# A two-branch recurrence: r's product splits the new state into two terms, and wide products replace most filler matmuls

**Profiler page.** One profiled execution on the slowest core, in us unless ns is written; L12 is line 12 of the kernel. 1 busy time (PEld: TensorE's weight loads), 2 busy tenths in 40 slices (PEclk: granted clock), 3 DMA queues, 4 the chain that ended last, 5 costly groups with the idle time before them and its releaser, 6 DMA issues.

```text
span 2086.9 us, 49942 instructions
## 1 busy us (share of the span) xinstructions
PE 1829.2 (88%) x14389; PEld 1628.6 (78%) x14390; DVE 1274.4 (61%) x4624; ACT 888.3 (43%) x2899; POOL 626.7 (30%) x661
## 2 busy tenths in 40 slices
PE   4789999999999999369999999688888988888896
PEld 2467999999997777239999998577777787787786
DVE  4344444454454434888888888344444677777776
ACT  2212444444442211415666665344444555455553
POOL 0065000000006400016677773000000555555551
PEclk9889999999999975669999999899999999999997
DMA  9611011111001100401111112444444211111111
GB/s 375 239 44 39 23 36 35 35 39 41 30 26 47 30 0 0 158 8 48 47 49 52 51 49 87 159 143 141 148 149 145 56 39 39 38 40 40 38 40 54
DMA packets 153497, 149.29 MB, mean 72 GB/s; under 512 B 16931, under 2 KB 134374, under 8 KB 153062
## 3 DMA queue, kind: packets, MB, share of 16 engines
q1 hardware_dynamic: 130820, 100.98, 14.6%
q0 software_dynamic: 21760, 46.18, 7.5%
q10 hardware_dynamic: 866, 1.51, 0.2%
HBM read 70.95 MB, written 77.66 MB: 71 GB/s over the span
## 4 chain that ended last, share of the span: by engine, by line
PE 67%; DMA 11%; DVE 10%; issue 8%; ACT 3%; POOL 1%; DVEq 1%; ACTq 0%; POOLq 0%; SPq 0%
DMA rows_g<-ys_dram,slot 10%; PE ps_y L735 8%; PE ps_up L1042 5%; PE ps_t L940 5%; PE ps_y L793 4%; PE ps_up L784 4%; PE ps_t L1053 4%; PE ps_up L916 3%; PE ps_y L929 3%; PE ps_t L753 3%; PE ps_t L751 3%; PE ps_rec L750 3%; PE ps_rec L748 3%; PE ps_rec L884 2%; PE ps_rec L1020 2%
## 5 line engine op out<-in xcount | busy, mean ns | idle before, releaser
L479 POOL DMA_INDIRECT rows_g<-ys_dram,slot x256 | 242.5, 947 | 531.1 <-DMA ys_dram<-slots_y 347.7
L623 ACT ACTIVATE probs<-ps_up,negmax 128x256 f32<-128x256 f32 x512 | 240.6, 483 | 324.5 <-DVE negmax L1447 324.5
L469 POOL DMA_INDIRECT xs_dram<-xn_tok,slot x256 | 250.6, 979 | 315.7 <-DVE slot L1349 217.0
L940 PE MATMUL ps_t<-v_sb,probsT 128*128 128x64 f32 x2048 | 262.7, 272 | 1.9 <-DVE ctx_sb L1430 1.4
L940 PEld LDWEIGHTS ps_t<-v_sb,probsT 128*128 128x128 f32 x2048 | 254.5, 196 | 4.1 <-issue 4.0
L735 PE MATMUL ps_y<-zeros 128*128 128x512 bf16 x752 | 219.4, 381 | 0.0
L1206 DVE SCALAR_TENSOR_TENSOR mixn<-ps_rec,cols_sb,th_r 128x16 f32<-128x16 f32 x256 | 59.9, 234 | 243.8 <-PE ps_rec L750 142.0
L1447 DVE TENSOR_REDUCE negmax<-ps_up 128x2 f32<-128x512 f32 x256 | 164.8, 685 | 32.1 <-PE ps_up L916 32.1
L916 PE MATMUL ps_up<-kT,qT 64*128 64x256 f32 x1536 | 128.8, 301 | 58.8 <-DVE kT L1403 58.1
L929 PE MATMUL ps_y<-misc,probs 128*128 128x128 f32 x1024 | 165.0, 285 | 0.6 <-ACT probs L623 0.5
L916 PEld LDWEIGHTS ps_up<-kT,qT 64*128 64x128 f32 x1536 | 102.7, 191 | 79.5 <-issue 61.0
(11 more groups left out here) (241 smaller groups left out, 4394.8 us busy)
## 6 DMA issues: line engine op xcount, KB each, us to landing
xs_dram<-zeros SPq DMA_DIRECT2D x52, 512.0 KB, 5.6
slots_x<-xs_dram SPq DMA_DIRECT2D x88, 256.0 KB, 3.0
ys_dram<-slots_y SPq DMA_DIRECT2D x84, 256.0 KB, 2.5
slots_x<-xs_dram SPq DMA_DIRECT2D x41, 128.0 KB, 2.1
ys_dram<-slots_y SPq DMA_DIRECT2D x40, 128.0 KB, 1.8
gate<-w_gate SPq DMA_DIRECT2D x1, 5120.0 KB, 20.7
down<-w_down SPq DMA_DIRECT2D x1, 5120.0 KB, 15.3
w_sb<-w POOLq DMA_DIRECT2D x16, 256.0 KB, 4.6
```

The lines of the kernel that those rows point to most:

```text
L469: nc.gpsimd.indirect_dma_start(xs_dram, bass.IndirectOffsetOnAxis(ap=slot[:, n, k:k + 1], axis=0), xn_tok[:, n, :], None).then_inc(scatter ...
L479: nc.gpsimd.indirect_dma_start(rows_g[:, i % 16, :], None, ys_dram, bass.IndirectOffsetOnAxis(ap=slot[:, i // TOPK1, i % TOPK1:i % TOPK1 + ...
L623: nc.scalar.activation(probs[:, a, i, :], ps_s[a][:, T * i:T * i + T], ACT.Exp, bias=negmax[:, a, i:i + 1], accum_out=sums[:, j % 4, i, a: ...
L940: last = nc.tensor.matmul(ps_ctx[:, P * i + HD * a:P * i + HD * a + HD], probsT[:, a, kc, P * i:P * i + P], v_sb[:, j % 2, kc, HD * a:HD * ...
```

**Old kernel.**

| what | value |
|---|---|
| time, median of three runs | 2086.27 us (2078.58 to 2091.38) |
| the profiled execution's own time, and its span | 2088.69 us, 2086.9 us |
| PE busy, PEld busy | 1829.2 us (88%), 1628.6 us (78%) |
| DVE busy, ACT busy, POOL busy | 1274.4 us (61%), 888.3 us (43%), 626.7 us (30%) |
| state updates (line 1221), first and last start | 119.3 and 755.4 us, 256 of them |
| first load of an expert unit's rows (line 360), start | 193.4 us |
| filler matmuls (line 735) | 752, 219.4 us busy |
| granted TensorE clock, 120 to 756 us | 1.00 in every 20 us stretch looked at |

**Computes.**

```python
def step(carry, inp):                       # T = 256 steps, batch B = 16
    h_ssm, h_rnn = carry                    # (16, 64) and (16, 128)
    bxt, dxt, gxt, iht = inp
    h_ssm = silu(h_ssm @ A.T + bxt)
    y_ssm = h_ssm @ Cw.T + Cb + dxt
    hh = h_rnn @ W_hh.T + b_hh
    i_r, i_z, i_n = split(iht, 3)
    h_r, h_z, h_n = split(hh, 3)
    r = sigmoid(i_r + h_r)
    z = sigmoid(i_z + h_z)
    n = tanh(i_n + r * h_n)
    h_rnn = (1.0 - z) * n + z * h_rnn
    y_rnn = h_rnn @ proj_w.T + proj_b
    return (h_ssm, h_rnn), gxt[:, :1] * y_ssm + gxt[:, 1:2] * y_rnn
...
# layer 0: x = x + scan(step)(layernorm(x)) * silu(moe0(layernorm(x)))   8 experts, top 2
# layer 1: x = x + attention(layernorm(x)) * silu(moe1(layernorm(x)))    160 experts, top 8
```

**Modification.** The state is never needed whole for r: with th_z = tanh(z/2), zg = (th_z + 1) * old state and nn = (th_z - 1) * candidate, the new state is 0.5 * zg - nn. The product for r is therefore made as two products into one bank, the first with 0.5 * whr on zg, the second with -whr on nn; the two scaled matrices are made once. v shares r's bank, so that one tanh takes both, and z gets a bank of its own with its identity product behind n's. On VectorE the product 1 - z goes away, and the update of the other state moves ahead of `sumn`. The products of z, of v and of zg run over 128 columns instead of 16: their 16 input columns are read eight times, and only the first 16 result columns are used. All fillers go from the steps that carry expert work; a bare step keeps one of 512 and one of 256 columns, in place of six of 512.

```diff
@@ -217,7 +218,7 @@
         ps_y = ctx.enter_context(nc.psum_tensor("ps_y", [P, 2, 512], F32))
         ps_t = [bank("ps_t0"), bank("ps_t1")]
 
-        ps_r, ps_n, ps_zv, ps_rows = ps_rec[0], ps_rec[1], ps_t[0], ps_t[1]
+        ps_rv, ps_n, ps_z, ps_rows = ps_rec[0], ps_rec[1], ps_t[0], ps_t[1]
 
         ps_qk, ps_v, ps_s, ps_ctx, ps_o = ps_rec[0], ps_rec[1], ps_up, ps_t[0], ps_t[1]
 
...
@@ -338,6 +342,10 @@
         pair_dram = nc.dram_tensor("pair_dram", (4 * P,), U8, kind="Internal").ap()
         par_dram = nc.dram_tensor("par_dram", (4 * P,), F32, kind="Internal").ap()
 
+        def r_and_v(n):
+
+            return ps_rv[:, 0:256].rearrange("p (k c) -> p k c", k=2)[:, :, 0:n]
+
         block = ctx.enter_context(nc.Block())
 
         @block.sync
...
@@ -518,10 +526,9 @@
 
             def step(t):
                 act.wait_ge(r_done, t + 1)
-                nc.scalar.activation(th_r[:, :], ps_r[:, 0:16], ACT.Tanh, scale=0.5).then_inc(thr_ready, 1)
-                act.wait_ge(zv_done, t + 1)
-                nc.scalar.activation(th_zv[:, :, :].rearrange("p k b -> p (k b)"), ps_zv[:, 0:32], ACT.Tanh,
-                                     scale=0.5).then_inc(thzv_ready, 1)
+                nc.scalar.activation(th_rv[:, :, :], r_and_v(16), ACT.Tanh, scale=0.5).then_inc(thrv_ready, 1)
+                act.wait_ge(z_done, t + 1)
+                nc.scalar.activation(th_z[:, :], ps_z[:, 0:16], ACT.Tanh, scale=0.5).then_inc(thz_ready, 1)
                 act.wait_ge(sumn_ready, t + 1)
                 nc.scalar.activation(cand[:, :], sumn[:, :], ACT.Tanh, scale=0.5).then_inc(cand_ready, 1)
 
...
@@ -729,42 +736,49 @@
             nc.tensor.matmul(ps_rec[0][:, :], ones, scr[:, 1024:1536], start=True, stop=True).then_inc(ranks_ready, 1)
             warm_b = zeros[:, :].bitcast(BF16)
 
-            def keep_warm(n):
+            def keep_warm(n, width=512):
 
                 for _ in range(n):
-                    nc.tensor.matmul(ps_y[:, 1, :], warm_b[:, 0:P], warm_b[:, 0:512], start=True, stop=True)
-
-            def input_r(t):
-
-                nc.tensor.matmul(ps_r[:, 0:16], ident, gin[:, 0, :, t], start=True, stop=False, skip_group_check=True)
-
-            def input_zv(t):
-                nc.tensor.matmul(ps_zv[:, 0:32], ident, gin[:, 1:3, :, t], start=True, stop=False,
+                    nc.tensor.matmul(ps_y[:, 1, 0:width], warm_b[:, 0:P], warm_b[:, 0:width], start=True, stop=True)
+
+            def eightfold(col):
+
+                return col.unsqueeze(1).to_broadcast([P, 8, 16])
+
+            def input_rv(t):
+                nc.tensor.matmul(r_and_v(16), ident, gin[:, 0:3:2, :, t % T], start=True, stop=False,
                                  skip_group_check=True)
+                nc.tensor.matmul(ps_rv[:, 128:256], aT, eightfold(hist_s[:, :, t]), start=False, stop=True,
+                                 skip_group_check=True)
+
+            def input_zg():
+                nc.tensor.matmul(ps_rv[:, 0:128], whr_zg[:, :], eightfold(zg[:, :]), start=False, stop=False,
+                                 skip_group_check=True).then_inc(zg_used, 1)
 
             def step(t, early=None, late=None):
 
+                pe.wait_ge(nn_ready, t + 1)
+                nc.tensor.matmul(ps_rv[:, 0:16], whr_nn[:, :], nn[:, :], start=False, stop=True,
+                                 skip_group_check=True).then_inc(r_done, 1)
                 pe.wait_ge(rnn_ready, t + 1)
-                nc.tensor.matmul(ps_r[:, 0:16], whr, hist_g[:, :, t], start=False, stop=True,
-                                 skip_group_check=True).then_inc(r_done, 1)
                 nc.tensor.matmul(ps_n[:, 0:16], whn, hist_g[:, :, t], start=True, stop=True).then_inc(n_done, 1)
-                nc.tensor.matmul(ps_zv[:, 0:16], whz, hist_g[:, :, t], start=False, stop=False, skip_group_check=True)
-                pe.wait_ge(ssm_ready, t + 1)
-                nc.tensor.matmul(ps_zv[:, 16:32], aT, hist_s[:, :, t], start=False, stop=True,
-                                 skip_group_check=True).then_inc(zv_done, 1)
+                nc.tensor.matmul(ps_z[:, 0:16], ident, gin[:, 1, :, t], start=True, stop=False,
+                                 skip_group_check=True)
+                nc.tensor.matmul(ps_z[:, 0:128], whz, eightfold(hist_g[:, :, t]), start=False, stop=True,
+                                 skip_group_check=True).then_inc(z_done, 1)
                 if early:
                     early()
-                keep_warm(4 if early is None else 1)
-
-                pe.wait_ge(thr_ready, t + 1)
-                input_r((t + 1) % T)
+                else:
+                    keep_warm(1)
+                    keep_warm(1, 256)
+
+                pe.wait_ge(thrv_ready, t + 1)
+                pe.wait_ge(ssm_ready, t + 2)
+                input_rv(t + 1)
                 if late:
                     late()
-                else:
-                    keep_warm(2)
-                pe.wait_ge(thzv_ready, t + 1)
-                pe.wait_ge(ssm_ready, t + 2)
-                input_zv((t + 1) % T)
+                pe.wait_ge(zg_ready, t + 2)
+                input_zg()
 
             def turn_rows(g):
                 pe.wait_ge(x0_in, 16 * (g + 1))
...
@@ -812,8 +826,10 @@
             pe.wait_ge(gin_dve, 2 * NG)
             pe.wait_ge(rnn_ready, 1)
             pe.wait_ge(zeros_ready, 1)
-            input_r(0)
-            input_zv(0)
+            pe.wait_ge(ssm_ready, 1)
+            pe.wait_ge(zg_ready, 1)
+            input_rv(0)
+            input_zg()
             keep_warm(16)
             with pe.Fori(0, STEPS_BEFORE // 4) as u:
                 for j in range(4):
...
@@ -1119,6 +1135,8 @@
 
             dve.wait_ge(consts_loaded, 16 * 7)
             chain(V.tensor_scalar(halfw[:, :], halfw[:, :], 0.5, None, ALU.mult))
+            chain(V.tensor_scalar(whr_zg[:, :], whr, 0.5, None, ALU.mult))
+            chain(V.tensor_scalar(whr_nn[:, :], whr, -1.0, None, ALU.mult))
             chain(V.tensor_tensor(gin_bias[:, 0:2], cols_sb[:, 0:2], cols_sb[:, 3:5], ALU.add))
             chain(V.tensor_copy(gin_bias[:, 2:3], cols_sb[:, 6:7]))
             V.scalar_tensor_tensor(out=gin_bias[:, 3:4], in0=cols_sb[:, 2:3], scalar=2.0, in1=cols_sb[:, 5:6],
...
@@ -1196,31 +1214,33 @@
             dve.wait_ge(slots0_ready, 1)
 
             V.memset(hist_s[:, :, 0], 0.0).then_inc(ssm_ready, 1)
+            V.memset(zg[:, :], 0.0).then_inc(zg_ready, 1)
+            V.memset(nn[:, :], 0.0).then_inc(nn_ready, 1)
             V.memset(hist_g[:, :, 0], 0.0).then_inc(rnn_ready, 1)
             dve.sem_inc(y0_out, 1)
 
             def step(t):
 
                 dve.wait_ge(n_done, t + 1)
-                dve.wait_ge(thr_ready, t + 1)
-                V.scalar_tensor_tensor(out=mixn[:, :], in0=ps_n[:, 0:16], scalar=cols_sb[:, 5:6], in1=th_r[:, :],
+                dve.wait_ge(thrv_ready, t + 1)
+                V.scalar_tensor_tensor(out=mixn[:, :], in0=ps_n[:, 0:16], scalar=cols_sb[:, 5:6], in1=th_rv[:, 0, :],
                                        op0=ALU.add, op1=ALU.mult).then_inc(dve_step, 1)
                 V.tensor_tensor(pren[:, :], ps_n[:, 0:16], gin[:, 3, :, t], ALU.add).then_inc(dve_step, 1)
-                dve.wait_ge(dve_step, t * 5 + 2)
+                V.scalar_tensor_tensor(out=hist_s[:, :, t + 1], in0=th_rv[:, 1, :], scalar=1.0,
+                                       in1=ps_rv[:, 128:144], op0=ALU.add, op1=ALU.mult).then_inc(ssm_ready, 1)
+                dve.wait_ge(dve_step, t * 2 + 2)
                 V.tensor_tensor(sumn[:, :], mixn[:, :], pren[:, :], ALU.add).then_inc(sumn_ready, 1)
-                dve.wait_ge(thzv_ready, t + 1)
-                V.tensor_scalar(omz[:, :], th_zv[:, 0, :], -1.0, 1.0, ALU.mult, ALU.add).then_inc(dve_step, 1)
-                V.scalar_tensor_tensor(out=zg[:, :], in0=th_zv[:, 0, :], scalar=1.0, in1=hist_g[:, :, t],
-                                       op0=ALU.add, op1=ALU.mult).then_inc(dve_step, 1)
-                V.scalar_tensor_tensor(out=hist_s[:, :, t + 1], in0=th_zv[:, 1, :], scalar=1.0,
-                                       in1=ps_zv[:, 16:32], op0=ALU.add, op1=ALU.mult).then_inc(ssm_ready, 1)
+                dve.wait_ge(thz_ready, t + 1)
+                dve.wait_ge(rnn_ready, t + 1)
+                V.scalar_tensor_tensor(out=zg[:, :], in0=th_z[:, :], scalar=1.0, in1=hist_g[:, :, t],
+                                       op0=ALU.add, op1=ALU.mult).then_inc(zg_ready, 1)
                 dve.wait_ge(cand_ready, t + 1)
-                dve.wait_ge(dve_step, t * 5 + 3)
-                V.tensor_tensor(newn[:, :], omz[:, :], cand[:, :], ALU.mult).then_inc(dve_step, 1)
-                dve.wait_ge(dve_step, t * 5 + 5)
-                V.scalar_tensor_tensor(out=hist_g[:, :, t + 1], in0=zg[:, :], scalar=0.5, in1=newn[:, :],
-                                       op0=ALU.mult, op1=ALU.add).then_inc(rnn_ready, 1)
-                dve.wait_ge(rnn_ready, t + 2)
```

(25 more changed lines are left out.)

**Outcome.** Run time went up by 2.6%.

The changed kernel takes 2143.01 us (median of ten runs, 2133.26 to 2145.6) against 2086.49 us for the kernel before: a ratio of 1.0263, with a 95% interval of 1.0241 to 1.0284, or about 56 us more. Nearly all of it lies in the recurrence. From the first to the last state update it took 636.1 us before and takes 692.8 us after; from the last update to the end of the span the two differ by 4 us (1331.5 and 1335.5). The granted clock was 1.00 from 120 us to the last update in both (up to 755 and to 809 us), so the difference does not come from the clock.

A forecast was written before the change was run, and what follows sets the result against it. The prediction took bare steps as bound by the state-to-state chain plus filler, expert steps by TensorE's gapless list. 37 us saved less 18 us lost gave about 19 us net: 2067 us, range 2040 to 2092.

The forecast's parts named there:

- The price of a wide pair, 0.26 us: TensorE, three pairs widened to 128 columns: 0.26 us each, from the down product's 0.52 for two such pairs.
- That TensorE's list sets the expert step: 160 expert steps, 2.51 us each: TensorE issues without a gap, so a shorter chain gains nothing there.
- the 0.11 that I had added: Expert steps: one filler removed, one float32 pair added, three pairs widened; +0.11 us a step, 18 us lost over 160.
- That the bare step becomes shorter: 96 bare steps: r waits only for the candidate term and most filler goes; 2.46 to 2.07 us, 37 us saved.
- The way to the other side that I named: Wide pairs cost full 0.26, no loads hidden, bare steps stop at 2.35: +23 us, 2109 us; slower by over 1% 0.15.

**Why the prediction was wrong.**

The forecast was about 19 us less, 2067 us; the kernel became about 56 us slower. The main cause is the way two of the three wide products read their input. The products of z and v stream 128 columns out of the state histories, where neighbouring columns lie 257 float32 elements apart, and each such pair (the two matmuls that a float32 product shows as) holds TensorE for 0.51 us instead of the 0.22 of a 16-column pair. With the histories laid out so that a step's 16 columns lie side by side, and nothing else changed, each such pair took 0.31 us and the kernel after fell from 2143.0 to 2057.0 us; its recurrence fell from 692.8 to 607.8 us, so the spread columns cost 85 us, 55 in the expert steps and 30 in the bare ones. With only those two wide products put into the kernel before, it rose from 2084.3 to 2209.7 us.

The Trainium skill states, on the page "SBUF — State Buffer" in the section "Door 1: The DMA port swizzle (why `[64,N]` ≈ `[32,N]`)", that SBUF has 16-byte cachelines and that "each access that crosses to a new line pays a penalty". The runs here agree in direction, 0.51 us a pair for columns 1028 bytes apart and 0.31 for ones side by side; that the line of memory is the reason was not tested by itself.

Point by point:

- **The price of a wide pair, 0.26 us, was the step that failed.** It was read from the down product of the experts, whose moving columns are packed, and used for all three wide pairs. It was no bad price for `zg`, which is packed too (0.22 measured), but z and v measured 0.51. It was also a mean of two cases that the traces tell apart: a packed wide pair takes 0.30 behind a narrow pair and 0.22 behind a wide one. The trace of before could not show what spread columns cost: at 16 columns a pair behind another narrow one takes 0.22 wherever its columns lie, and packing the histories in the kernel before left its recurrence at 637.1 us against 636.1.
- **That TensorE's list sets the expert step, so a shorter chain gains nothing there, held for the kernel as changed.** The step went from 2.51 to 2.94 us, and from 400 to 600 us only 3 of 68 steps show a wait on TensorE. Of the 0.43, 0.35 went away with the packed histories (2.59). The 0.08 to 0.09 that stayed is near the 0.11 that I had added for the extra pair and the widening, but that is luck. In half of the packed steps from 400 to 600 us (38 of 77) TensorE waits for v's update, and so it does with z and v narrow (2.60 at a granted clock of 1.00); from the distances of the starts I estimate these waits at 0.10 us a step, so that the packed list without them would take about 2.50, no more than before. The forecast had no such wait.
- **That the bare step becomes shorter was right in direction, but the size was off.** I forecast 2.07 us a step and 37 us saved; the kernel after gave 2.34 and 13 us, because v's and z's wide pairs filled TensorE's list in the bare steps too: in a traced step r's input was ready 0.43 us before its product started. With packed histories the bare step is 2.03 and the saving 43 us, so the chain of the new order was priced well.
- **The way to the other side that I named was not the one that happened.** I let it cost 23 us, by wide pairs at their full 0.26 and bare steps of 2.35 us. The bare steps did come to 2.34, but the pairs that did the harm cost twice 0.26.

With 14 us lost in the expert steps and 43 us saved in the bare ones, the version with packed histories comes out near what had been forecast for the kernel as changed (27 us under before, against 19): the account of the bare step was sound, the loss in the expert steps was near the forecast by luck, and one term was read from an operand with another layout.

**What to carry to other kernels.**

When a matmul is widened, price it from a row whose moving operand has the same distance between columns, not only the same number of them, and the same kind of product ahead of it; at 16 columns a spread and a packed operand cost the same 0.22 us here, so a narrow product can hide a bad layout. Before widening for the clock's sake, pack the operand: here that was worth 85 us at the price of two changed tile shapes. And on an engine whose list has no gaps, sum its starts before counting on a shorter chain elsewhere.

**What the runs showed of the hardware that was not expected.**

- A float32 pair on 128 columns, at a granted clock of 1.00, was priced by two things, the distance of its columns and the pair ahead of it. Behind a narrow pair it took 0.51 us from start to start with 1028 bytes between columns and 0.30 to 0.31 with 16 columns side by side, in a history of 257 steps as in a tile of 16 columns alone. Behind a wide pair it took 0.46 to 0.47 spread and 0.22 packed (the last from tiles other than the histories).
- With z's and v's products narrow, the two fillers of a bare step left as they were, the granted clock fell to 0.50 (1.2 GHz) in the bare steps and came back to 1.00 (2.4 GHz) only at about 390 us, well into the expert steps, though TensorE's records show it 98% busy in a stretch at 0.50 (19.56 of 20 us, from 130 us on). The six runs of that kernel had a median of 2238 us. With the wide products, in the kernel after and in its packed version, the clock was at 1.00 in the same steps (120 to 809 us and 120 to 727 us).
